# 64 matmuls without a reader, at three places of a cross-attention and quantised feed-forward kernel

**Profile.** The page is one execution under the profiler, slowest core; times in us unless marked ns, Lnnn a source line. Parts: engine busy times, 40 slices in busy tenths (PEclk is TensorE's granted clock), DMA queues, the critical chain, the costliest instruction groups (busy, mean ns, idle before and its releaser), DMA issues.

```text
span 384.2 us, 6157 instructions
## 1 busy us (share of the span) xinstructions
PE 300.7 (78%) x1802; PEld 146.6 (38%) x1802; DVE 300.9 (78%) x513; ACT 276.2 (72%) x302; POOL 214.4 (56%) x262
## 2 busy tenths in 40 slices
PE   0329679999989959975794798989898989896283
PEld 0225445455545524432231243434343433433141
DVE  5769764589989886898626939898989899899931
ACT  3845856999984837466159889999998989896400
POOL 2470376457767984476402245748484756667632
PEclk9999999999999998999698579999999999999859
DMA  6917976100060294478780000000000000000001
GB/s 240 300 49 220 342 288 263 55 3 0 3 111 1 41 157 83 84 108 138 193 191 0 2 1 0 27 29 27 29 29 29 28 27 29 27 29 27 28 29 55
DMA packets 26959, 31.90 MB, mean 83 GB/s; under 512 B 17952, under 2 KB 17968, under 8 KB 26160
## 3 DMA queue, kind: packets, MB, share of 16 engines
q1 hardware_dynamic: 22256, 18.92, 16.8%
q0 software_dynamic: 4672, 12.59, 13.1%
HBM read 23.09 MB, written 4.19 MB: 71 GB/s over the span
## 4 chain that ended last, share of the span: by engine, by line
PE 55%; DVE 17%; issue 12%; POOL 5%; ACT 5%; DMA 4%; POOLq 0%; DVEq 0%; ACTq 0%
PE ps L1057 16%; PE ps L1134 15%; PE ps L1156 11%; PE ps L1138 4%; PE ps L1149 4%; DMA halves<-halves 2%; DVE stage L946 2%; PE ps L1021 2%; DVE pair_s L950 2%; DMA halves<-stage 1%; ACT gT L539 1%; POOL h_half L424 1%; DVE halves L747 1%; DVE stage L933 1%; PE ps L1040 1%
## 5 line engine op out<-in xcount | busy, mean ns | idle before, releaser
L1134 PE MATMUL ps<-halves,q1T 128*128 128x512 f16 x256 | 67.1, 409 | 20.6 <-issue 19.8
L1057 PE MATMUL ps<-ct,gT 128*128 x228 | 55.4, 395 | 7.0 <-ACT gT L539 6.1
L1057 PE MATMUL ps<-ct,hT 128*128 x228 | 57.3, 390 | 4.2 <-issue 4.1
L1156 PE MATMUL ps<-halves,stage 128*128 128x512 f16 x256 | 59.5, 387 | 1.2 <-DVE stage L933 1.2
L456 POOL DMA_INDIRECT out_dram<-ct,gidx x16 | 27.9, 1745 | 35.9 <-DVE ct L970 34.7
L1134 PEld LDWEIGHTS ps<-halves,q1T 128*128 128x128 f16 x256 | 24.5, 103 | 57.3 <-issue 35.3
L574 ACT ACTIVATE stage<-ps,a 128x1024 f32<-128x1024 f32 x32 | 34.7, 1105 | 14.6 <-PE ps L1138 14.5
L946 DVE SCALAR_TENSOR_TENSOR stage<-stage,pair_s,ct 128x2048 f32<-128x2048 f32 x16 | 37.5, 2343 | 1.4 <-POOL pair_s L442 1.4
L941 DVE SCALAR_TENSOR_TENSOR stage<-stage,pair_s,ct 128x2048 f32<-128x2048 f32 x16 | 37.6, 2353 | 0.6
L1156 PEld LDWEIGHTS ps<-halves,stage 128*128 128x128 f16 x256 | 24.6, 100 | 32.2 <-issue 4.8
L950 DVE TENSOR_REDUCE pair_s<-stage 128x1 f32<-128x2048 f32 x16 | 36.4, 2277 | 0.0
(11 more groups left out here) (174 smaller groups left out, 591.5 us busy)
## 6 DMA issues: line engine op xcount, KB each, us to landing
stage<-in_L_ffn_w_dram SPq DMA_DIRECT2D x2, 4096.0 KB, 14.4
stage<-in_ctx_dram SPq DMA_DIRECT2D x4, 1024.0 KB, 9.0
x_slots<-in_L_ffn_b_dram POOLq DMA_DIRECT2D x4, 1024.0 KB, 9.9
ct<-in_L_ffn_ln_g_dram SPq DMA_DIRECT2D x1, 1024.0 KB, 5.3
ct<-in_L_ffn_ln_b_dram SPq DMA_DIRECT2D x1, 1024.0 KB, 7.8
x_slots<-in_x_dram,gidx POOLq DMA_INDIRECT x16, 3.7
out_dram<-ct,gidx POOLq DMA_INDIRECT x16, 4.1
halves<-halves SPq DMA_TRANSPOSE x8, 3.1
```

The lines of the kernel that those rows point to most:

```text
L1057: last = nc.tensor.matmul(dst, lhsT(a * KD + k), ct[:, bass.ds(off + (b * KD + k) * D, D)], start=(n == 0 and k == 0), stop=(n == 2 and k ...
L1134: nc.tensor.matmul(ps_z[:, c], q1T[:, t * D + k * P:t * D + (k + 1) * P], w1T[:, c.start // P:c.stop // P, k, :], start=(k == 0), stop=False)
L1156: last = nc.tensor.matmul(ps_o[p], q2T[p][:, k * P:(k + 1) * P], w2T[:, k, :], start=(k == 0), stop=(k == KF - 1))
```

**Old kernel.**

- time, median of 3 runs: 384.27 us (384.18 to 385.35)
- the profiled execution: 385.96 us, its span 384.2 us
- busy share of the span: TensorE 78%, VectorE 78%, ScalarE 72%, GpSimd 56%
- granted TensorE clock, mean: 0.95
- granted clock 186 to 188, 188 to 190, 190 to 192, 192 to 194 us: 1.00, 0.62, 0.52, 1.00
- granted clock 206 to 208, 208 to 210, 210 to 226, 226 to 228 us: 1.00, 0.74, 0.50, 0.99
- granted clock 360 to 362, 362 to 364, 364 to 372, 372 to 374 us: 1.00, 0.64, 0.50, 0.80
- VectorE busy 230 to 260, 260 to 290, 290 to 320 us: 28.60, 27.44, 28.65 of 30 us

**Computes.**

```python
x = x + _L0_xattn_ref(_layernorm(x), itok, ctx, ctx, ctx)   # silu(h@Wg.T) * (h@Wu.T) @ Wd.T of the token's expert
x = x + _L0_ffn_ref(_layernorm(x), w1, b1, ln_g, ln_b, w2, b2)

def bitlinear158(x, w, b):
    xq = act_quant(rms_norm(x))          # 8-bit rows
    wq = weight_quant(w)                 # -1, 0, 1 times the mean of |w|
    return jnp.einsum('bsd,od->bso', xq, wq) + b
def _L0_ffn_ref(x, w1, b1, ln_g, ln_b, w2, b2):
    h = jax.nn.silu(bitlinear158(x, w1, b1))      # 512 -> 2048
    h = jax.nn.gelu(h, approximate=False)
    h = layer_norm(h, ln_g, ln_b)
    return bitlinear158(h, w2, b2)                # 2048 -> 512
```

**Change tried.** A helper `fill` is added. It issues matmuls of 128x128 by 128x512 on the first 512 columns of `q1T`, each with start and stop set, into a PSUM bank that nobody reads before it is written anew. It is called three times: 16 matmuls ahead of the first z (and ahead of the waits for the weights), 24 behind the z of the fourth tile, and 24 behind the second product of the last but one pair.

```diff
+        ps_void = [bank(7), bank(3)]
...
+            def fill(dst, count):
+                for n in range(count):
+                    nc.tensor.matmul(dst, q1T[:, 0:P], q1T[:, 0:D], start=True, stop=True)
...
+            pe.wait_ge(inv_rows_ok, 1)
+            fill(ps_void[0], 16)
             for w in range(2):
                 pe.wait_ge(wT_in[w], 16 * PIECES)
             pe.wait_ge(b1_rows_in, 6 * 16)
...
             first_product(2)
             first_product(3)
+            fill(ps_void[0], 24)
             for n in range(PAIRS):
                 A, B = 2 * n, 2 * n + 1
...
                 second_product(B, 1)
+                if n == PAIRS - 2:
+                    pe.wait_ge(act_ok, 2 * T)
+                    fill(ps_void[1], 24)
```

**Outcome.** Change in run time: +1.0%.

The changed kernel took 387.36 us (median of 7 runs, 386.43 to 388.48); the kernel before took 383.24 us beside it (7 runs, 380.93 to 385.35). The ratio is 1.010, with a 95% interval of 1.0065 to 1.0135: 2.5 to 5.2 us slower, 3.8 us by the ratio.

What follows compares the result with a forecast made beforehand. TensorE was taken to bound two of the three places. From 384.27 us, -0.6 at the first z, +5.2 behind the fourth tile's z and -1.7 in the tail gave 387.2 us, range 385.0 to 389.0.

Steps and rivals of the forecast that it cites:

- The first term: Ahead of the first z: 16 products start it 1.0 us late but save about 1.6 us; -0.6 us.
- The second term: Behind the fourth tile's z: 24 products delay tile 0's transposes by their full-speed worth, never taken back; +5.2 us.
- The third term: Tail: 24 products keep the clock full for 2.9 us, less because it may still fall; -1.7 us.
- strongest way to a faster kernel: Fourth tile's z: full clock sooner, net cost about 2 us; tail gives 2.9 us; 382.8 us, faster given 0.04.

**Why the prediction's total was right and two of its three terms were not.**

The prediction was 387.2 us, with 385.0 to 389.0, and 387.36 us was measured. The sign and the total held. Of the three terms, the first had the wrong sign and the second was too large in company; the errors cancelled, and that was luck. In what follows z is the first product of the second stage, made tile by tile and ahead of the pairs of tiles that the stage works on.

**Main cause.** The change is slower because of the 16 matmuls ahead of the first z and the 24 behind the fourth tile's z, which stand in front of work that the whole pipeline of pairs waits for. The 16 alone made the kernel 0.75% (0.36 to 1.15%, 2.9 us) slower, the 24 alone 1.15% (0.75 to 1.55%, 4.4 us), both together 1.21% (0.81 to 1.61%, 4.6 us), all 64 products 1.0% (0.65 to 1.35%, 3.8 us). Nothing behind takes such a delay back: from tile 2's transposes to the first transposes of the last pair, all eight traces take 118.01 to 118.04 us, with or without the products.

**The first term, -0.6 us, was wrong; the 16 products alone measured +2.9 us (1.4 to 4.4).** The prediction saw TensorE idle for 2.50 us before the first z, and the clock fall there, and concluded that 3.5 us of matmuls would almost fit into the wait and save the clock. (By its own rows the saving was 3.35 - 1.89 = 1.5 us and not 1.6.) That was one execution. What ends the wait is the last DMA that transposes a piece of the weights. SyncE's row of these DMAs, in its timeline from 150 to 200 us, for the kernel before, only the tail's products, all 64 and only the 16:

```profile
159.91 27.09 SPq L328 DMA_TRANSPOSE halves<-stage  x8
159.94 25.78 SPq L329 DMA_TRANSPOSE halves<-stage  x8
159.22 26.84 SPq L329 DMA_TRANSPOSE halves<-stage  x8
158.34 27.06 SPq L329 DMA_TRANSPOSE halves<-stage  x8
```

The rows end at 187.00, 185.72, 186.06 and 185.40 us. In the second column below, z's start is counted from that end; in the third, the start of z's second half from the start of the last four transposes of the first stage:

| products ahead of z | traces | z starts, us | second half, us |
|---|---|---|---|
| none, clock falls | kernel before; only the 24 behind the fourth tile's z | 1.93, 1.92 | 6.70, 6.62 |
| none, clock stays | only the tail; the tail with its gaps filled | 1.93, 1.94 | 2.99, 3.46 |
| 4 | only those 4 | 1.99 | 3.74 |
| 16 | all 64; only the 16; the 16 and the 24 | 3.86, 5.15, 4.18 | 6.03, 6.03, 6.03 |

Without the 16 products z starts 1.92 to 1.99 us behind the last of these DMAs: the weights set its start. With them it starts 1.9 to 3.2 us later than that, and always 6.03 us in the last column: the products set it. Without them TensorE waits 2.3 to 2.5 us and loses the clock in two traces, and waits 0.3 to 0.6 us and keeps it in two. The 16 save 0.6 to 0.7 us in the one kind and cost 2.6 to 3.0 us in the other. With 4 products, 0.9 us, the kernel took 383.49 us against 383.25, the same. So it is the length of the delay that costs, not that there are products. Taken over all eight traces, and supposing that the clock would have stayed full in the three that have the 16, the 16 cost 1.8 us on average: an estimate, inside the measured 1.4 to 4.4 us but below its middle, and what makes up the rest isn't shown. Why the last DMA is sometimes later wasn't settled.

**The second term, +5.2 us, held for the 24 products alone (+4.4 us, 2.9 to 5.9) but not on top of the 16: there they added 1.8 us, uncertain by about 2 us either way.** The prediction took it that TensorE had no slack there and that the clock, once back, stays full until the tail. Both are true of the one trace it read, in which half clock lasted until 226.0 us. It is the only one of the eight in which it lasted so long; in the others the clock came back between about 212 and 217.5 us. In the four of these without the 24 products, TensorE idled 1.39 or 1.40 us for GpSimd before tile 0's transposes, so that TensorE didn't bound this place, then 2.11 or 2.12 us before the next z, and the clock fell a second time at 229.5 to 234.6 us:

| | from tile 0's to tile 2's transposes, us |
|---|---|
| kernel before, clock back at 226.0 | 20.03 |
| the 16 alone; the tail alone; the tail with gaps filled; 4 ahead of z | 23.66, 22.08, 23.71, 22.10 |
| with the 24 products: all 64; the 24 alone; the 16 and the 24 | 20.04, 20.04, 20.04 |

The 24 products fill that slack, and in none of the three traces that have them does this second fall come, so they give back 2.0 to 3.7 us of their 5.2. From the start of the fourth tile's z to tile 2's transposes the three take 34.12, 33.64 and 33.90 us, and the five without them 31.92 to 34.17 us: in the traced executions the 24 products cost 0.8 us on average. The three traced executions with them are the fastest of their kernels, though, and the timed 4.4 us for the 24 alone says that untraced ones pay more. The mean clock of the untraced ones, about 0.944 against 0.958 in the traced one, stands for some 11 us more at half clock, by estimate, about as much as lies between 216 and 226.0 us. That in these the half clock lasted until about 226 us, and the products cost their full price, is argued and not shown. The prediction's strongest way to a faster kernel, that the 24 products bring the full clock back sooner, didn't show: in all three traces it was back, at 215.3 to 216.6 us, before the first of them started.

**The third term, -1.7 us, fits what was measured, but so does no gain at all.** This term is for the 24 products in the tail, behind the second product of the last but one pair, which were to keep the clock full for the last pair. The prediction said that the gaps of 1.7 and 1.9 us around the transposes might still let the clock fall, and took a part of 2.9 us. The tail alone gave 0.36% (0 to 0.72%, 1.4 us). From the last pair's first transposes to the end of the span the five traces without products there take 18.77 to 20.08 us, 19.59 on average, the two with the 24 products 19.78 (all 64) and 18.66 (the tail alone). In the trace of the changed kernel the clock fell at 366.8 us in place of 362.6, and the 32 products took 9.07 us. With both gaps filled by 14 more products this stretch took 17.03 us, 2.6 less than the average, with the clock full and the 32 products at 7.07 us, and the kernel was 0.6% (0.3 to 0.9%, 2.3 us) faster. On top of the other two places the tail can't be told from nothing (1.0 against 1.21% slower, with intervals that overlap).

**The base.** The prediction subtracted from 384.27 us; beside the changed kernel, before measured 383.24. Its own difference was 2.9 us, the measured one 3.8.

**What to carry to other kernels.**

A wait in one trace is a sample: before work is put into it, ask what ends it and whether that can come earlier, since filler that outlasts the shortest such wait delays in every execution in which the wait is short. Filler clearly paid here only where the next real work was known to come later (the tail, behind a chain of GpSimd and VectorE) and where it bridged every gap up to that work: 2.3 us (1.2 to 3.5) against 1.4 us (0 to 2.8) with the gaps left open, though these two can't be told apart. Prices of single places that act on the same clock needn't add: the two that cost 2.9 and 4.4 us alone cost 4.6 us together, so time them together before adding them up.

**What the runs showed of the hardware.**

The unchanged kernel's time varied from 380.9 to 385.9 us over 29 executions, with mean granted clocks of 0.936 to 0.957, and which stretches ran at half clock differed between traces of the same code: the half clock that began near 209 us in the trace of before ended near 226.0, after 12.8 us of uninterrupted matmuls; with only the 24 products it began at about the same time and ended near 216. By the Trainium skill, "TensorE: Matmul & The Clock Gate", section "Part 1: The HAM clock gate", the monitor behind the clock runs freely and does not restart with the kernel, so the point of change differs between runs of one kernel. That it differs agrees with these traces. The same section puts the spread at 500 ns either way; here it was larger, for the full clock came back 2.6 to 4.1 us after the matmuls of the fourth tile's z began in seven of the eight traces and 12.8 us after in the trace of before.

The clock also fell where TensorE was never idle for long at a time: in the run with the 16 products alone at 234.6 us, 0.8 us after matmuls had resumed, with two gaps of 1.40 and 2.11 us some 8 us apart ahead of it, and in the changed kernel in the gap of 1.89 us between the two groups of transposes, although 5.34 us of matmuls had ended 3.5 us before. Such a gap doesn't always do it. In the last pair but one, all eight traces have gaps of 0.9 and 1.9 us around 1.07 us of transposes, and the clock fell there in two of them: in the second gap at 343.7 us with only the tail's products, and 0.4 us behind it at 349.0 us with only the 24 behind the fourth tile's z.
